# Late loads moved behind the delta rule's inverse, settings moved onto GpSimd, eleven filter taps moved onto VectorE, and zero products put into two chains of waits

**Trace summary.** The page is one execution under the profiler, slowest core; times in us unless marked ns, Lnnn a source line. Parts: engine busy times, 40 slices in busy tenths (PEclk is TensorE's granted clock), DMA queues, the critical chain, the costliest instruction groups (busy, mean ns, idle before and its releaser), DMA issues.

```text
span 903.7 us, 10586 instructions; the slowest of 8 cores (886.9 to 903.7 us)
## 1 busy us (share of the span) xinstructions
PE 771.3 (85%) x4141; PEld 397.8 (44%) x4141; DVE 432.3 (48%) x862; ACT 338.0 (37%) x511; POOL 105.7 (12%) x120
## 2 busy tenths in 40 slices
PE   5556688398997979988899797999999998789998
PEld 2445525134444335643444433664344454543443
DVE  3433214649844537635984453643433328934322
ACT  3446522024673034533467303543212246433121
POOL 2044800210000010001000001101000123100000
PEclk9555565579998989999999898996999968999999
DMA  7930000000000000000000002000000000000000
GB/s 163 294 105 1 2 1 0 0 1 1 0 1 1 0 1 1 1 1 0 1 1 1 0 1 93 1 1 1 0 0 1 0 1 1 1 1 1 0 1 12
DMA packets 9974, 15.65 MB, mean 17 GB/s; under 512 B 3970, under 2 KB 6788, under 8 KB 9412
## 3 DMA queue, kind: packets, MB, share of 16 engines
q1 hardware_dynamic: 9924, 14.97, 5.9%
HBM read 14.70 MB, written 0.26 MB: 17 GB/s over the span
## 4 chain that ended last, share of the span: by engine, by line
PE 67%; DVE 14%; issue 8%; ACT 5%; POOL 4%; POOLq 1%; DMA 0%; ACTq 0%; SPq 0%; DVEq 0%; PEldq 0%
PE banks L658 61%; DVE work L1614 5%; POOL delta L2527 3%; ACT L2070 2%; ACT work L2070 2%; PE banks L693 1%; ACT delta L2070 1%; PE banks L802 1%; POOL work L2477 1%; DVE hT L1492 1%; ACT sq L2070 1%; PE banks L762 1%; POOLq L621 1%; PE banks L808 1%; PE banks L1309 0%
## 5 line engine op out<-in xcount | busy, mean ns | idle before, releaser
L2070 ACT ACTIVATE work<-banks 128x512 f32<-128x512 f32 (+8 forms) x266 | 176.0, 679 | 281.1 <-PE banks L658 273.8
L658 PE MATMUL banks<-work,weights 128*128 128x512 f32 (+3 forms) x440 | 213.0, 612 | 7.4 <-DVE work L1824 2.3
L658 PEld LDWEIGHTS banks<-work,weights 128*128 128x128 f32 (+2 forms) x440 | 80.7, 193 | 105.7 <-issue 87.8
L1614 DVE TENSOR_REDUCE work<-banks 128x1 f32<-128x512 f32 (+3 forms) x192 | 113.2, 620 | 28.7 <-PE banks L658 27.5
L658 PE MATMUL banks<-km,qs 128*128 128x512 f32 (+5 forms) x224 | 95.1, 450 | 7.8 <-DVE work L1614 2.7
L658 PE MATMUL banks<-delta 32*32 32x32 f32 (+7 forms) x1072 | 67.4, 297 | 38.9 <-issue 10.8
L1882 DVE TENSOR_TENSOR work<-work,banks 128x512 f32<-128x512 f32 x64 | 44.0, 688 | 100.5 <-ACT work L2070 76.9
L658 PE MATMUL banks<-hT,weights 128*128 128x512 f32 x156 | 82.4, 639 | 1.9 <-ACT work L2070 1.2
L658 PEld LDWEIGHTS banks<-delta 32*32 32x32 f32 (+2 forms) x1072 | 46.1, 166 | 59.7 <-issue 26.8
L658 PE MATMUL banks<-qa,km 128*128 128x512 f32 (+5 forms) x256 | 72.0, 374 | 0.4
L658 PE MATMUL banks<-work 128*32 128x512 f32 (+8 forms) x778 | 66.8, 404 | 4.0 <-ACT work L2070 3.8
(11 more groups left out here) (268 smaller groups left out, 778.5 us busy)
## 6 DMA issues: line engine op xcount, KB each, us to landing
weights<-in_mo_gate SPq DMA_DIRECT2D x1, 2048.0 KB
weights<-in_mo_up SPq DMA_DIRECT2D x1, 2048.0 KB
weights<-in_mo_down SPq DMA_DIRECT2D x1, 2048.0 KB, 10.6
weights<-in_ff_w SPq DMA_DIRECT2D x1, 1024.0 KB
delta<-in_band_qk SPq DMA_DIRECT2D x1, 320.0 KB
delta<-in_band_kq SPq DMA_DIRECT2D x1, 320.0 KB
xT<-in_x SPq DMA_DIRECT2D x1, 256.0 KB, 2.5
weights<-in_win_weight SPq DMA_DIRECT2D x1, 256.0 KB
```

The source lines that it names most:

```text
L658: return pe.matmul(o, lhsT, rhs, start=start, stop=stop, skip_group_check=True)
L1614: dve.tensor_reduce(mx[:, g % 2, n:n + 1], s1[:, i % 2, 0:e - a], AX.X, ALU.max)\
L2070: return act.activation(o, i, fn, **k)
```

**Timings so far.**

- median of 3 runs: 900.12 us (898.16 to 902.42)
- the profiled execution: 905.47 us, span of its slowest core (5) 903.7 us
- spans of the 8 cores: 886.9 to 903.7 us
- PE, DVE, ACT, POOL busy: 85%, 48%, 37%, 12% of the span
- PE's share of the chain that ended last: 67%, "issue" 8%, POOL 4%
- first norm, `solve`: 0 to 114.7 us
- `mix`: 114.7 to 163.1 us
- `late_ready`: 163.2 to 176.3 us
- everything else: 176.4 to 903.7 us

**Task.**

```python
q, k, v = silu(causal_conv(x @ Wq)), ...              # 512 tokens, 4 heads of 32
T = where(tri, 0, -(kb @ k.T)); T = inverse of (I - T) by rows   # chunks of 32 tokens
u, w = T @ v, T @ kb
def step(S, (qi, ki, ui, wi)):                        # 16 chunks, one after the other
    u2 = ui - wi @ S
    oi = qi @ S + where(mask, 0, qi @ ki.T) @ u2
    return S + ki.T @ u2, oi
fs, fl = fir(v, fir_short), fir(v, fir_long)          # 3 and 31 taps per channel
router = softmax(gelu([x, stats(fs, fl, delta)] @ Wr1) @ Wr2)
o = router mix of fs, fl, delta, plus id_scale * v; x += rmsnorm(o) @ Wo
x += ffn(layernorm(x)); x += causal attention; x += ffn; ... band attention, MoE, window attention, MoE
```

**Change tried.**

1. SP waits for `wu_ready` 2, the end of the inverse, before it issues the late loads.
2. `OWN_TAPS` = 8: DVE computes the short filter's three taps ahead of the norm's inverse square root, and eight of the long filter's taps in its waits: one behind the first `xa_ready`, one behind the block copies, one in each of the levels 1 to 3, three behind the last block copies. POOL adds 22 products in place of 32, and at the end DVE's sum `own_sum`.
3. The settings of DVE's `late_ready` and POOL's clearing of `km` become a new part `mix` on POOL, which runs while the other engines do `mix`. Tiles that must keep them lie outside the work area now (`kept`, `km`). Nothing waits for `prepared` 3 any longer.
4. PE makes two zero products of 512 columns behind z in each level and one behind y in levels 2 to 4; in the scan one of 256 columns behind each product with the state, and in chunks 1 to 4 behind each update too.
5. u is made ahead of w, and DVE turns u before it spreads w; ACT waits for `wu_ready` 2.

```diff
-LATER_TAPS = [(n, k) for k in range(1, FIRL) for n, length in enumerate((FIRS, FIRL)) if k < length]
+OWN_TAPS = 8
+LATER_TAPS = [(1, k) for k in range(1 + OWN_TAPS, FIRL)]
...
+            sp.wait_ge(sig["wu_ready"], 2)
             for k in LATE_CONSTS:
...
                     m.then_inc(sig["y_ready"], 1)
+                    if n > 1:
+                        fill(1, banks[:, STATE_TERM, :])
...
                     m.then_inc(sig["z_ready"], 1)
+                    fill(2, banks[:, STATE_TERM, :])
...
-                for src, bank in ((kb_tok, PAIR), (vb_tok, UPDATE)):
+                for src, bank in ((vb_tok, UPDATE), (kb_tok, PAIR)):
...
                             .then_inc(sig["ws_ready"], 1)
+                        stay_warm(banks[:, PAIR, :], STEP_WARM)
                         pe.wait_ge(*due("u2_ready", c))
...
                         outputs(c - BEHIND)
+                    elif 1 <= c < NC - 1:
+                        stay_warm(banks[:, PAIR, :], STEP_WARM)
...
+                    if step in (1, FIRS + 1):
+                        dve.tensor_scalar(dst, v_all[:, at:at + L], column, None, ALU.mult).then_inc(sig["fir_step"], 1)
+                    else:
+                        dve.wait_ge(*due("fir_step", step - 1))
+                        dve.scalar_tensor_tensor(dst, v_all[:, at:at + L], column, dst, ALU.mult, ALU.add)\
+                            .then_inc(sig["fir_step"], 1)
...
+                        own_tap(2 + n)
...
+                for k in range(2 + LEVELS, 1 + OWN_TAPS):
+                    own_tap(k)
                 dve.wait_ge(*due("wu_ready", 1))
+                dve.transpose(u2.rearrange("p c k -> p (c k)"), banks[:, UPDATE, :]).then_inc(sig["ub_ready"], 1)
+                dve.wait_ge(*due("wu_ready", 2))
...
+                pool.wait_ge(*due("fir_step", FIRS + OWN_TAPS))
+                pool.wait_ge(*due("product_added", len(LATER_TAPS)))
+                pool.tensor_tensor(f3[:, 1, :], f3[:, 1, :], own_sum, ALU.add).then_inc(sig["product_added"], 1)
```

More of the change, by code:

```diff
@@ L365, in hybrid_network @@
         beta_t = A.take(L)
+        own_sum = A.take(L)
         gram_joins = A.take(LEVELS, L)
@@ L405, in hybrid_network @@
         work = sb("work", [P, WORK_WORDS])
+        km = sb("km", [P, 3, J, L], F32R)
+        kept = Arena(sb("kept", [P, 2 * NT * P + NT * H * 32 + L]))
+        va = kept.take(NT, H, 32)
+        mst = kept.take(2, NT, P)
+        ones_row = kept.take(L, rows=1)
         W = Arena(work)
[L407 to L409 removed]
         xf = W.take(L)
@@ L1899, in solve, with tap, own_tap @@
                 dve.tensor_scalar(beta_t, beta_t, 0.5, 0.5, ALU.mult, ALU.add).then_inc(sig["beta_step"], 1)
+                def tap(dst, n, k, step):
+                    at = FIRL - (FIRS, FIRL)[n] + k
+                    column = dw["de_fir"][:, n * FIRS + k:n * FIRS + k + 1]
+                    if step in (1, FIRS + 1):
[4 more added lines that the diff above has]
+                            .then_inc(sig["fir_step"], 1)
+                def own_tap(k):
+                    tap(own_sum, 1, k, FIRS + k)
+                dve.wait_ge(*due("values_ready", 1))
+                for k in range(FIRS):
+                    tap(f3[:, 0, :], 0, k, k + 1)
                 inverse(2 * NT * DH, cx[:, 64:64 + 2 * NT * DH], 1e-6)
@@ L2336, in first_products @@
                 act.wait_ge(*due("values_ready", 1))
-                for n in range(2):
-                    product(f3[:, n, :], n, 0).then_inc(sig["first_taps"], 1)
+                product(f3[:, 1, :], 1, 0).then_inc(sig["first_taps"], 1)
             def later_products(first, last):
@@ L2528, in solve, with mix, link @@
                         .then_inc(sig["product_added"], 1)
-            def late_ready():
+                pool.wait_ge(*due("fir_step", FIRS + OWN_TAPS))
+                pool.wait_ge(*due("product_added", len(LATER_TAPS)))
+                pool.tensor_tensor(f3[:, 1, :], f3[:, 1, :], own_sum, ALU.add).then_inc(sig["product_added"], 1)
+            def mix(kind):
+                done = [0]
+                def link(ins):
+                    done[0] += 1
+                    ins.then_inc(set_up, 1)
+                    pool.wait_ge(set_up, done[0])
+                link(pool.memset(w_rows[:, :].bitcast(F32), 0.0))
+                link(pool.memset(selectors[:, :].bitcast(F32), 0.0))
+                for row in (0, PART_ROWS):
+                    link(pool.tensor_copy(selectors[row:row + E_FF, :], ident[0:E_FF, 0:E_FF]))
+                link(pool.tensor_copy(ident_b[:, :], ident[:, :]))
                 for n in range(3):
-                    pool.memset(km[:, n, :, :].bitcast(F32), 0.0).then_inc(zeroed_km, 1)
+                    link(pool.memset(km[:, n, :, :].bitcast(F32), 0.0))
                 pool.wait_ge(loaded_late, n_late)
-                pool.wait_ge(prepared, 3)
+                for k in mask_b:
+                    link(pool.tensor_copy(mask_b[k][:, :], masks[k]))
+                for kind, bias in part_bias.items():
+                    columns = lambda t: t.rearrange("p (g k) -> p k g", k=2)
+                    b = columns(w[VARIANT[kind]["pre"] + "_bqk"])
+                    for key in range(2):
+                        link(pool.tensor_scalar(columns(bias[:, :])[:, key, :], b[:, key, :], late["split_cols"][:, key:key + 1],
+                                                late["split_cols"][:, 2:3] if key else None,
+                                                ALU.mult, *((ALU.add,) if key else ())))
+                link(pool.memset(va, 1.0))
+                link(pool.memset(mst, 0.0))
+                link(pool.memset(ones_row, 1.0))
             def zero_masks(kind):
@@ L2543, in _ @@
                 pool.memset(zero, 0.0).then_inc(blocks_zero, 1)
-            run_parts(pool, dict(norm=norm, attend=attend, route=route, solve=solve, before_moe=zero_masks, late=late_ready))
+            run_parts(pool, dict(norm=norm, attend=attend, route=route, solve=solve, mix=mix, before_moe=zero_masks))
 def kernel(**inputs):
```

56 lines of the change are left out of this document (16 added, 40 removed).

**After the run.** The edit saved 3.4% of the run time.

The changed kernel takes 868.7 us (median of 4 runs, 868.3 to 870.1) beside 899.3 us of the kernel before: the ratio is 0.966, interval 0.963 to 0.969, 30.6 us less. The forecast was 873.0, range 864 to 884. The kernel before was timed once more for this ratio, so its median is of 4 runs and not of 3. In some executions the cores of a die ran at a lower clock and took several per cent longer, whatever the kernel; those are left out of every ratio and count here. The profiled execution took 868.72 us, the span of its slowest core (4) is 866.9.

What follows compares the result with a forecast made beforehand. Bounds, all in the first 176 us: PE's standstills, POOL's last tap, DVE's settings and PE's lower clock. Terms -7.4 +2.0 -5.9 -13.1 +0.3 -3.0 = -27.1, against 900.1 giving 873.0 us, range 864 to 884.

Steps and rivals of the forecast that it cites:

- Late loads: Grams, scores, first y products: loads moved behind the inverse shrink PE's standstills to at most 2.2, 0, 1.2 us; -7.4 us.
- The loads over the burst: Burst of last outputs ending the scan: moved loads delay an instruction block, PE stands still; +2.0 us, bounds 0 and 3.7.
- The rival in which the loads give the gain back: Burst and start of `mix`: fetches under load stall PE, +3.7 to +5 us, about 880; 0.25 shared with standstills that stay.
- Taps: Between scan and `mix`: with fewer adds POOL ends some 5 us ahead of DVE's copies, so `mix` starts earlier; -5.9 us.
- Settings: Behind `mix`: DVE's chain ahead of the norm's first product goes, covered by POOL during `mix` until near 121; -13.1 us.
- rival of an outlasted `mix`: POOL's settings end after `mix`, each us beyond taking one of the 13.1, up to 886 us; no separate chance given.
- ACT's table load: Start of `mix`: no longer hidden behind POOL's taps, it delays DVE's first step; +0.3 us.
- Zero products: Inverse and scan: higher clock for two levels, u and w and five half steps; -3.0 us, bounds +0.9 and -9.5.
- The rest: The later 727 us: forecast not to move by more than 4 us.
- The rival of the slower side: After 180 us: if PE's 13 us pause ends the 0.81 clock, removing it carries 0.81 into attention; 915 us, chance 0.03.

Runs made afterwards that it cites:

- the run with 512 columns: The changed kernel with each zero product of the scan 512 columns wide in place of 256; ratio 0.966 to the kernel before.

**Why the prediction was right or wrong.**

The sum was -27.1, the cores without 0.81 show -31.0, the medians -30.6. The direction, the four places and most of the sizes were right; two terms were not, and both errors made the forecast too small. By its terms:

- **Late loads: -7.4 forecast, 10.4 to 11.3 measured** (79.4 to 69.0 alone, 79.4 to 68.1 with all but the zero products of the inverse). This is the step that was mis-sized. The gaps forecast were at most 2.2, 0 and 1.2; 1.82, none and 0.32 came, so 1.2 us more than allowed for. The other 2 to 3 us come from what I counted nowhere under this term: once PE stands still no longer, the clock rises to 1.00 at 43.2, three us before the first zero product. I had tied each rise to the zero products. The 0.9 between 10.4 and 11.3 also holds the taps in the levels and the new order of u and w; neither the order nor the short filter's taps on DVE were tried alone. The runs on either side agree: 10.4 for the loads alone and 2.4 for the whole change with early loads (79.4 to 77.0) are 12.8 of the 13.2.
- **The loads over the burst: +2.0 forecast, 0 measured.** This step failed. I took the 6.35 to 7.65 us from block to block from a loaded stretch near 40; here the packet was over after 3.4, which with the 1.2 us to PE is 4.6, less than the 4.9 forecast for the block. The block lasted even 5.9 (88.5 to 94.4); that alone would still have left 0.5 to 1.8 us of the 6.35 to 7.65. So the latency under load is what I had wrong. The rival in which the loads give the gain back falls with it.
- **Taps: -5.9 forecast, -5.3 measured** (the wait behind DVE's copies was 5.4 on those four cores and is 0.1). POOL ends 5.6 us ahead of the copies, 5 was forecast; six taps given back cost 3 us. Own taps cost nothing that shows in the sum. The scan itself, from its first copy to DVE's last, is 0.3 shorter (30.0 to 29.7).
- **Settings: -13.1 forecast, -13.2 measured.** They end at 116.8, 121 was forecast: no rival of an outlasted `mix`.
- **ACT's table load: +0.3 forecast, 0 measured.** `mix` is 42.7 in both.
- **Zero products: -3.0 forecast, -1.9 measured.** The inverse gave what was forecast for it (0.6 - 1.6 - 1.1 = -2.1), by another way: all four levels at 1.00 on six of the eight cores, each 0.5 to 0.9 us shorter (3.80 to 4.26 after 4.75), and u and w at 0.50 for most of their time on seven. The scan gave nothing in place of 0.9.
- **The rest:** +1.1 us, under the bound of 4 and within what this stretch varies by.

The terms measured: -11.3 for the loads, -0.3 in the scan, -5.3 for the taps, -13.2 for the settings, -1.9 for the zero products and +1.1 for the rest are -30.9. The 3.9 us of the first term and the 2.0 of the burst, less 1.1 too much for the zero products and the 1.1 of the rest, make most of the difference to the forecast.

The rival of the slower side: its pause is no cause. In the run with 512 columns the 13 us of standstill are gone, 0.81 is there, and it ends at 180 all the same. But its stage is real. A shorter kernel has more of its attention ahead of 180 us, and behind the norm's first product cores at 0.81 take 2.7 to 3.9 us more than the others in three of the profiles (727.0 and 724.3 in that run), 1.2 and 2.0 more in two, and nothing more in three. Whether part of the gain is paid back that way stays open.

**What to carry to other kernels.**

Where an engine stands still for microseconds with nothing owed to it, count its instructions between the standstills; if the count repeats, look for the packet on the instruction queue and for what fills the DMA engines at that time, and move those transfers to where the code is thin. Here the standstills cost twice, once by themselves (8.6 us) and once by the clock that they kept low (2 to 3 us), so their removal has to be priced together with the work behind it at the higher clock. Zero products are worth nothing until they are tested for the clock that they bring: here eleven held it, nineteen did nothing, and more and wider ones at the same places and around them gave 4 us.

**What the runs showed of the hardware that I had not expected.**

- At a DMA share of about 1.0 a packet of instructions was over 3.0 to 8.6 us after its block was entered, by the place in the program; with idle engines it was over after 1.6 to 2.4 us at the first standstill, which still left 1.8 us.
- The upper clock of 0.81 first reads at 19.7 to 21.6 us and is followed by 1.00 from 178.9 to 184.0 in each of the eight profiles that have it (of fourteen), always on pairs of neighbouring cores (0 and 1, 2 and 3, 4 and 5, 6 and 7), one to three pairs, whatever the kernel did in between; it makes `mix` 46.7 to 48.8 us long in place of 39.5 to 46.1. All executions of the kernel before that count on the two later chips read a mean clock of 0.882 or less on the slowest core, and two of four of the changed kernel showed a lowered one. Whether the kernel has a part in that stays open. The Trainium skill (TensorE: Matmul & The Clock Gate, "Seeing it yourself") has a die drop to 13/16 when a third core runs dense products; a profile with two cores of each die at 0.81, and dense products on all eight after 184 us at 1.00, does not agree.
